# An adaLN block on eight cores: modulation and biases folded into the K, V, Q, G weights on chip

## The chip, the cores and the metric

The kernel runs on the 8 cores of one Trainium2 chip, four on each of two dies. All cores run one program on their own piece of the data and don't talk to each other. A core has TensorE (PE in the profile, its weight loads PEld), VectorE (DVE), ScalarE (ACT), GpSimd (POOL) and SyncE (SP), which here issues every DMA. Each engine works through its own list of instructions in the order written and stops where a semaphore is not yet high enough. The metric is the device time of the slowest core in microseconds, as a median over runs.

## What is computed

For each of two batches (2048 tokens, 256 channels) the reference computes a transformer block whose layer norms are modulated by a condition vector `c`:

```python
mod = silu(c) @ wmod                      # six vectors of 256: sa, ca, ga, sb, cb, gb
h = layernorm(x) * (1 + ca) + sa
x = x + ga * attention(h)
h = layernorm(x) * (1 + cb) + sb
x = x + gb * ffn(h)                       # ternary weights, silu(up) * gate, down
```

Attention is linear attention in chunks of 64 tokens over 16 heads: `q, k, v = h @ W.T + b`, a gate `sigmoid(h @ Wg.T + bg)`, rope and `elu + 1` on q and k, a running sum of `k v` over the chunks, and `gate * (q S) / (q Z)`, then the output projection. The magnitudes of `ga` and `gb` are held at 0.25 or more.

## The kernel before

**Tiling.** A core owns 512 tokens of one batch and also needs the running sum over all tokens ahead of them. So it normalises and projects 8 groups of 256 tokens: six of the prefix, for which only `k` is wanted, and its own two, which need `k`, `q`, `v` and `g`. `ORDER = (0, 1, 2, 6, 3, 4, 5, 7)` is the order of the groups, and k in the helpers below is a position in it. Ten units (eight `k`, two `q`) go through rope and `elu + 1`; two values and two gates are projected besides. Then come attention, the second norm and the FFN.

**A group's way, before.** DVE takes statistics (`tile_stats`, `mean_var`), POOL makes `1/std` and the offset (`norm_factors`), in batches: group 0, then 1 and 2, then 3 and 4, then 5 and 6, then 7. ACT normalises (`normalise`), PE transposes (`turn_rows`), ACT applies scale and shift out of PSUM into f32 (`modulate_first`), DVE casts to f16 (`norm_high`), and POOL subtracts to get the low half (`norm_low`; DVE for the first group). PE multiplies high by high, high by low and low by high for each of two token tiles and two channel halves, 12 matmuls in f16 (`project`), and adds the bias with two matmuls of `pick` and `bias_a`.

**A unit's way.** `rotate` on DVE (two multiplications out of PSUM), `add_rope` on POOL, `cut_above` on DVE, `exp` on ACT, `elu_one` on DVE. For the first five units it is this; later ones do the cut on ACT. `sum_prefix` on PE then multiplies the keys with the normalised rows.

**What sets the order.** Every list is written out by hand at the end of each engine's block. Three places matter here. On ACT, `sum_abs(n)` sums the magnitudes of one sixth of the FFN weights and waits for their load; the first stands ahead of `exp(0)`. On DVE, `second_columns()` waits for the second half of the modulation (`mod_columns(1)` on PE) and stands ahead of `elu_one(0)` and `tile_stats(4)`. On PE, `mod_columns(1)` and `gate_row()` stand ahead of the second unit. SP issues all loads back to back, and their order is the order of their data.

Of the kernel before, what the change touches and what calls it, by code (L numbers as in the profile page):

```python
# [57 lines left out]
K, V, Q, G = (slice(D * n, D * (n + 1)) for n in range(4))  # L58

# [11 lines left out]
S_G = 0.5 * S_W  # L71

# [19 lines left out]
def block_kernel(nc, x, small_t, rope_t, w_mod_a, w_mod_b, w_k, w_vqg, b_attn, w_out, b_out, w_up, w_gate, w_down,  # L92
                 mask_t, out):
    ctx = ExitStack()
    with ctx:
# [3 lines left out]
        def sem(name):  # L99
# [15 lines left out]
        s_n_row = sb("s_n_row", [1, P])  # L115
# [4 lines left out]
        cv_scale = sb("cv_scale", [P, DC])  # L120
# [16 lines left out]
        wv_bias = sb("wv_bias", [P, D])  # L137
# [65 lines left out]
        h32 = o[:].rearrange("p i s d -> p i (s d)").rearrange("p i (c t) -> p i c t", c=DC)  # L203
# [20 lines left out]
        ps_mod = [bank[b][:, 0:2 * DC].rearrange("p (c n) -> p c n", c=DC) for b in (7, 3)]  # L224
# [26 lines left out]
        n1_turned, h32_made, n1_hi_made, n1_lo_first, n1_lo_made = [  # L251
            sem(n) for n in ("n1_turned", "h32_made", "n1_hi_made", "n1_lo_first", "n1_lo_made")]
# [24 lines left out]
        rows_split = lambda k: (n1_lo_made, k) if k else (n1_lo_first, 1)  # L277
# [11 lines left out]
        def _(sp):  # L289
# [5 lines left out]
            load_x(ORDER[0])  # L295
            sp.wait_ge(ba_zeroed, 1)
            sp.dma_start(ba[::BIAS_ROWS // 2], b_attn.broadcast_to([2, 4 * D])).then_inc(s_ba, 16)
            sp.dma_start(wmod[:, :, 0:2 * D], chunked(w_mod_a)).then_inc(s_wmod_a, 16)
# [4 lines left out]
            sp.dma_start(rope[:], rope_t).then_inc(s_rope, 16)  # L303
            sp.dma_start(wf32[:, 0].rearrange("p (c e) -> p c e", c=DC), chunked(w_up)).then_inc(s_wf[0], 16)
            load_x(ORDER[3])
            sp.dma_start(wa32[:, :, D:4 * D], chunked(w_vqg)).then_inc(s_wvqg, 16)
            load_x(ORDER[4])
            sp.dma_start(wf32[:, 1].rearrange("p (c e) -> p c e", c=DC), chunked(w_gate)).then_inc(s_wf[1], 16)
            load_x(ORDER[5])
            sp.dma_start(mask[:], mask_t).then_inc(s_mask, 16)  # L310
            sp.dma_start(wf32[:, 2].rearrange("p (e d) -> p e d", e=EC), w_down.rearrange("(e p) d -> p e d", p=P)).then_inc(s_wf[2], 16)
            load_x(ORDER[6])
            load_x(ORDER[7])
            sp.dma_start(wo32[:], chunked(w_out)).then_inc(s_wo, 16)
# [11 lines left out]
        def _(pool):  # L326

            nc.gpsimd.memset(ba[:], 0.0).then_inc(ba_zeroed, 1)
            nc.gpsimd.memset(minus_half[:], -0.5).then_inc(const_made, 1)
            nc.gpsimd.memset(s_n_row[:], S_N).then_inc(const_made, 1)  # L330
            nc.gpsimd.memset(mean_mat[:], 1.0 / (D * E)).then_inc(const_made, 1)
            nc.gpsimd.memset(pick[:], 0.0).then_inc(picks_zeroed, 1)
            pool.wait_ge(picks_zeroed, 1)
            pool.wait_ge(const_made, 3)
            nc.gpsimd.memset(pick[0:1], S_N).then_inc(picks_made, 1)
            nc.gpsimd.memset(pick[BIAS_ROWS // 2:BIAS_ROWS // 2 + 1], S_N).then_inc(picks_made, 1)
# [3 lines left out]
            nc.gpsimd.memset(wv_sum[:, :, :, QF:QW], 1.0 / D).then_inc(const_made, 1)  # L340
# [20 lines left out]
            def norm_low(k):  # L361

                pool.wait_ge(n1_hi_made, k + 1)
                nc.gpsimd.tensor_tensor(n1_lo[:, ORDER[k]], h32[:, k % 2], n1_hi[:, ORDER[k]], ALU.subtract).then_inc(n1_lo_made, 1)  # L364
# [119 lines left out]
        def _(act):  # L484
# [58 lines left out]
            def modulate_first(k):  # L543
# [5 lines left out]
                if k >= 2:  # L549
                    act.wait_ge(*rows_split(k - 2))  # L550
# [912 lines left out]
```

## Time and profile before

| | us |
|---|---|
| runs shown | 121.34, 123.15, 124.21 (median 123.15) |
| profiled execution, span of its slowest core (core 1) | 120.9 |
| spans of the eight cores in it | 116.6 to 120.9 |
| PE, DVE, ACT, POOL busy on core 1 | 100.7, 87.6, 60.1, 70.8 |

The page gives the profiled execution's span, from first to last instruction of its slowest core, and no separate time for it; the lowest run is 0.4 us above that span and the median 2.25 us above it. Busy times are sums over the whole span. Times in rows are microseconds from the start of the core's span.

### The profile page before, as it was taken

Reading aid. Unit: us, or ns where it says so; the run is one execution under the profiler, and the core shown is the slowest. Engines: PE = TensorE matmul, PEld = TensorE weight load, DVE = VectorE, ACT = ScalarE, POOL = GpSimd, SP = SyncE. Lnnn points to the kernel's source line nnn. Section 1 sums busy time; section 2 is a strip of 40 time slices with the busy share of each in tenths; the row PEclk is TensorE's granted clock in tenths of the full one; section 3 lists DMA queues with packets and bytes.
Section 4 is the critical chain, followed back from the end, with each engine's and each line's share of the span. In section 5 each row is a group of like instructions: output and inputs, shape, how many; then the busy total and the mean of one; then the engine's idle time right before and its main releaser. Section 6 shows DMA issues by size and latency. Waiting matters only on the chain.

```text
span 120.9 us, 1996 instructions; the slowest of 8 cores (116.6 to 120.9 us)
## 1 busy us (share of the span) xinstructions
PE 100.7 (83%) x732; PEld 77.0 (64%) x732; DVE 87.6 (72%) x171; ACT 60.1 (50%) x104; POOL 70.8 (59%) x78
## 2 busy tenths in 40 slices
PE   0029989993999999996989939995899989999980
PEld 0029968561886677765657627882667867888860
DVE  0623928868998979999999997697779886042622
ACT  4305369294798568738401454746343563436300
POOL 7150425719337877585989939966691672316530
PEclk9999999987588888888888888888557888888888
DMA  3699998999910000000000000000000000000022
GB/s 82 130 320 262 295 296 224 309 340 288 296 58 3 0 0 5 0 0 0 0 3 0 5 0 0 0 5 0 0 0 0 5 3 0 0 0 0 5 87 87
DMA packets 5246, 9.40 MB, mean 78 GB/s; under 512 B 370, under 2 KB 2802, under 8 KB 5236
## 3 DMA queue, kind: packets, MB, share of 16 engines
q1 hardware_dynamic: 5236, 9.27, 25.5%
q8 instruction: 6, 0.10, 0.3%
q14 instruction: 4, 0.03, 0.1%
HBM read 8.74 MB, written 0.52 MB: 77 GB/s over the span
## 4 chain that ended last, share of the span: by engine, by line
PE 43%; DVE 21%; DMA 12%; issue 8%; SPq 7%; POOL 5%; ACT 3%; DVEq 0%; ACTq 0%; POOLq 0%
DMA x_sb<-in_x 12%; PE bank L1322 7%; PE bank L1323 7%; PE bank L1199 6%; PE bank L1343 3%; PE bank L1341 3%; PE bank L1154 3%; PE bank L1156 3%; PE bank L1158 3%; PE bank L1132 2%; DVE k_pre L925 2%; DVE k_pre L762 2%; DVE neg L742 2%; PE bank L1162 2%; DVE rot L740 2%
## 5 line engine op out<-in xcount | busy, mean ns | idle before, releaser
L1322 PE MATMUL bank<-n_hi,w 128*128 128x256 f16 x64 | 18.1, 319 | 0.1
L358 POOL TENSOR_TENSOR rot<-rot,neg 128x512 f32<-128x512 f32 x10 | 14.1, 1418 | 7.0 <-DVE neg L742 7.0
L1323 PE MATMUL bank<-n_lo,w 128*128 128x256 f16 x64 | 18.2, 320 | 0.0
L1154 PE MATMUL bank<-wa_hi,n_hi 128*128 128x256 f16 x56 | 16.9, 301 | 0.3 <-DVE n_lo L728 0.3
L1156 PE MATMUL bank<-wa_lo,n_hi 128*128 128x256 f16 x56 | 16.9, 302 | 0.0
L1158 PE MATMUL bank<-wa_hi,n_lo 128*128 128x256 f16 x56 | 16.9, 301 | 0.0
L1199 PE MATMUL bank<-k_pre,n 128*128 128x256 f32 x48 | 15.1, 472 | 1.6 <-DVE k_pre L762 1.6
L348 POOL TENSOR_TENSOR rstd<-var_s,minus_half 128x4 f32<-128x4 f32 (+1 forms) x5 | 5.9, 1183 | 14.0 <-DVE var_s L720 14.0
L425 POOL TENSOR_TENSOR hid_lo<-n 128x512 f16<-128x512 f32 x7 | 8.1, 1156 | 9.8 <-ACT n L623 9.8
L1199 PEld LDWEIGHTS bank<-k_pre,n 128*128 128x128 f32 x48 | 10.9, 239 | 4.5 <-DVE k_pre L762 2.3
L1094 PE MATMUL bank<-silu_c,wmod 128*128 128x1 f32 x32 | 5.4, 299 | 8.2 <-DMA wmod<-in_w_mod_a 8.2
L711 DVE BATCH_NORM_STATS2 stats<-x_sb 128x6 f32<-128x256 f32 x16 | 6.0, 415 | 8.2 <-DMA x_sb<-in_x 8.2
L364 POOL TENSOR_TENSOR n_lo<-o,n_hi 128x512 f16<-128x512 f32 x7 | 8.7, 1255 | 5.3 <-DVE n_hi L725 5.3
L943 DVE SCALAR_TENSOR_TENSOR n<-n,bank 128x512 f32<-128x512 f32 x8 | 5.5, 685 | 8.6 <-PE bank L1323 8.6
L410 POOL TENSOR_TENSOR wf<-wf,x_sb 128x1024 f32<-128x1024 f32 x4 | 10.8, 2708 | 0.0
L1094 PEld LDWEIGHTS bank<-silu_c,wmod 128*128 128x128 f32 x32 | 5.4, 261 | 8.2 <-DMA wmod<-in_w_mod_a 8.2
L594 ACT ACTIVATE n<-x_sb,offset,rstd 128x256 f32<-128x256 f32 x16 | 8.4, 591 | 4.1 <-POOL offset L352 4.1
L740 DVE TENSOR_TENSOR rot<-bank,rope 128x512 f32<-128x512 f32 x10 | 6.8, 684 | 2.9 <-PE bank L1162 2.8
L1322 PEld LDWEIGHTS bank<-n_hi,w 128*128 128x128 f16 x64 | 7.3, 113 | 2.2 <-POOL n_lo L420 0.5
L1343 PE MATMUL bank<-w,hid_lo 128*128 128x256 f16 x32 | 8.5, 305 | 0.0
L1341 PE MATMUL bank<-w,n 128*128 128x256 f16 x32 | 8.5, 305 | 0.0
L553 ACT ACTIVATE o<-bank,sa_low,ca_scale 128x256 f32<-128x256 f32 x12 | 5.9, 562 | 5.0 <-PE bank L1132 5.0
(143 smaller groups left out, 243.9 us busy)
## 6 DMA issues: line engine op xcount, KB each, us to landing
x_sb<-in_x SPq DMA_DIRECT2D x8, 256.0 KB, 11.4
wmod<-in_w_mod_b SPq DMA_DIRECT2D x1, 1024.0 KB, 11.3
wf<-in_w_up SPq DMA_DIRECT2D x1, 1024.0 KB, 13.0
wf<-in_w_gate SPq DMA_DIRECT2D x1, 1024.0 KB, 19.0
wf<-in_w_down SPq DMA_DIRECT2D x1, 1024.0 KB, 19.5
wa<-in_w_vqg SPq DMA_DIRECT2D x1, 768.0 KB, 15.2
wmod<-in_w_mod_a SPq DMA_DIRECT2D x1, 512.0 KB, 5.8
wa<-in_w_k SPq DMA_DIRECT2D x1, 256.0 KB, 6.3
```

The source lines that it names most:

```text
L358: nc.gpsimd.tensor_tensor(pairs(rot[:, u % 2]), pairs(rot[:, u % 2]), pairs(neg[:, u % 2])[:, :, ::-1], ALU.add)\
L410: nc.gpsimd.tensor_tensor(wf_cut[n], wf_cut[n], clipped[:, m % 3], ALU.subtract).then_inc(excess_made, 1)
L740: nc.vector.tensor_tensor(heads(rot[:, u % 2]), heads(ps[:, :]), rope[:, tiles(g), 0:DK].unsqueeze(2).broadcast_to([P, TILES, H, DK]), ALU ...
L1094: last = nc.tensor.matmul(dst[:, c, n:n + 1], wmod[:, kk, col:col + P], silu_c[:, kk:kk + 1], start=kk == 0, stop=kk == DC - 1)
L1154: nc.tensor.matmul(dst[:, s], n1_hi[:, g, c, toks], wa_hi[:, c, cols], start=s == 0 and c == 0, stop=False, skip_group_check=True)
L1156: nc.tensor.matmul(dst[:, s], n1_hi[:, g, c, toks], wa_lo[:, c, cols], start=False, stop=False, skip_group_check=True)
L1158: nc.tensor.matmul(dst[:, s], n1_lo[:, g, c, toks], wa_hi[:, c, cols], start=False, stop=False, skip_group_check=True)
L1199: last = nc.tensor.matmul(ps_m[:, c], n1[:, TILES * g + s, c * P:(c + 1) * P], k_pre[:, n % 2, s], start=n == 0 and s == 0 and c == 0, sto ...
L1322: nc.tensor.matmul(dst[:, e], w[:, c, ee], h2_hi[:, i, c], start=c == 0, stop=False)
L1323: last = nc.tensor.matmul(dst[:, e], w[:, c, ee], h2_lo[:, i, c], start=False, stop=c == DC - 1)
L1341: nc.tensor.matmul(ps_y2[i][s], hid_hi[:, i, e, toks], w_down3[:, e], start=e == 0 and (s == 0 or i == OG - 1), stop=False, skip_group_che ...
L1343: last = nc.tensor.matmul(ps_y2[i][s], hid_lo[:, i, e, toks], w_down3[:, e], start=False, stop=e == EC - 1, skip_group_check=True)
```

## The change

The modulated input `n * (1 + ca) + sa` times `W` plus `b` is rewritten as `n` times a scaled weight, with an offset. The weights themselves are changed on chip: row by row `W * (1 + ca)`, plus a row that carries `sa @ W + b`. That works because the normalised rows are stored with 1 added to each element (the `valid` term, now also for the core's own rows), so a constant row spread over the 256 channels comes out as the bias.

```diff
+OFFSETS = ((K, 3, 0), (V, 3, D), (QG, 6, 0))
 # PE
+            def sum_offsets(n):
+                cols, b, first = OFFSETS[n]
+                dst = bank[b][:, first:first + cols.stop - cols.start]
+                pe.wait_ge(sa_made, 1)
+                if n == 0:
+                    pe.wait_ge(s_wk, 16)
+                else:
+                    pe.wait_ge(s_wvqg, 16)
                 for c in range(DC):
+                    nc.tensor.matmul(dst, sa_rows[:, c], wa32[:, c, cols], start=c == 0 and first == 0, stop=False, skip_group_check=True)
...
+                nc.tensor.matmul(dst, pick[:], bias_a[:, cols], start=False, stop=True, skip_group_check=True).then_inc(offsets_summed, 1)
             def gate_row():
                 pe.wait_ge(s_wmod_b, 16)
                 pe.wait_ge(silu_spread, 1)
-                pe.wait_ge(shift_made, 1)
+                pe.wait_ge(wv_full, DC)
+                pe.wait_ge(wk_full, DC)
 # in project(), for each of the 14 projections
-                for s in range(TILES):
-                    last = nc.tensor.matmul(dst[:, s], pick[:], bias_a[:, cols], start=False, stop=True, skip_group_check=True)
 # DVE
+            def key_weights(c):
+                if c == 0:
+                    dve.wait_ge(offsets_summed, 1)
+                nc.vector.scalar_tensor_tensor(w_full(c, K), wa32[:, c, K], ca_scale[:, c:c + 1], offset_rows(0), ALU.mult, ALU.add)\
+                  .then_inc(wk_full, 1)
+            def norm_low(k):
+                dve.wait_ge(n1_hi_made, k + 1)
+                nc.vector.tensor_tensor(n1_lo[:, ORDER[k]], by_chunk(turn_bank["n", k]), n1_hi[:, ORDER[k]], ALU.subtract).then_inc(n1_lo_made, 1)
-            def value_weights():
-                nc.vector.tensor_scalar(cv_scale[:], ca_scale[:], S_O / S_N, None, ALU.mult).then_inc(wv_sum_made, 1)
...
 # ACT
-            def modulate_first(k):
...
+            def norm_high(k):
+                act.wait_ge(n1_turned, k + 1)
+                nc.scalar.activation(n1_hi[:, ORDER[k]], by_chunk(turn_bank["n", k]), ACT.Copy).then_inc(n1_hi_made, 1)
 # PE's list
+            keep_busy(10)
             mod_columns(0)
             turn_rows(0)
-            keep_busy(6)
+            sum_offsets(0)
+            keep_busy(3)
             project_unit(0, "k")
             turn_rows(1)
             turn_rows(2)
+            project_unit(1, "k")
+            project_unit(2, "k")
+            sum_offsets(1)
+            sum_offsets(2)
             mod_columns(1)
             gate_row()
-            project_unit(1, "k")
-            project_unit(2, "k")
-            sum_value_bias()
             turn_rows(3)
```

`value_weights`, `query_gate_weights` and the high and low halves are built in the same way for V (two pieces of 256 columns) and Q with G (two of 512); the high halves are cast on ACT, the low halves come from DVE for K and V and from POOL for Q and G. The seven `norm_low` of POOL are gone. `value_weights` moves from the middle of DVE's list to behind `rotate(1)`.

SP's list before, from the first load of rows on (name of the tile, then of the input; `wf` are the FFN weights, `wmod` the modulation's, `wa` those of attention):

```order
L291 DMA x_sb<-in_x 128x512
L297 DMA ba<-in_b_attn 2x1024
L298 DMA wmod<-in_w_mod_a 128x2x512
L299 DMA wa<-in_w_k 128x2x256
L291 DMA x_sb<-in_x 128x512 x2
L302 DMA wmod<-in_w_mod_b 128x2x1024
L303 DMA rope<-in_rope_t 128x512
L304 DMA wf<-in_w_up 128x2x1024
L291 DMA x_sb<-in_x 128x512
L306 DMA wa<-in_w_vqg 128x2x768
L291 DMA x_sb<-in_x 128x512
L308 DMA wf<-in_w_gate 128x2x1024
```

The same stretch of SP's list now:

```order
L295 DMA wmod<-in_w_mod_a 128x2x512
L297 DMA ba<-in_b_attn 2x1024
L291 DMA x_sb<-in_x 128x512
L299 DMA wa<-in_w_k 128x2x256
L291 DMA x_sb<-in_x 128x512 x2
L302 DMA rope<-in_rope_t 128x512
L303 DMA wa<-in_w_vqg 128x2x768
L291 DMA x_sb<-in_x 128x512 x3
L307 DMA wmod<-in_w_mod_b 128x2x1024
L291 DMA x_sb<-in_x 128x512 x2
L310 DMA wf<-in_w_up 128x2x1024
```

The first rows stand behind `w_mod_a`, `w_vqg` stands ahead of the fourth group's rows, and `w_mod_b` and `w_up` stand behind the sixth and the last group's.

ACT's list now, from the first normalisation to the fourth and fifth (L578 normalise, L487, L492 and L497 high halves of the weights, L538 norm_high, L516 sum_abs, L544 exp, L507 gate magnitudes):

```order
L578 ACTIVATE n<-x_sb,offset,rstd 128x256 x2
L487 ACTIVATE wa_hi<-wa 128x256 x2
L538 ACTIVATE n_hi<-bank 128x512
L578 ACTIVATE n<-x_sb,offset,rstd 128x256 x4
L538 ACTIVATE n_hi<-bank 128x512 x2
L516 ACTIVATE w,abs_sums<-wf 128x1024
L544 ACTIVATE neg<-neg 128x512
L492 ACTIVATE wa_hi<-wv_sum 128x256 x2
L497 ACTIVATE wa_hi<-wa 128x512 x2
L516 ACTIVATE w,abs_sums<-wf 128x1024
L507 ACTIVATE gates<-bank 128x512
L578 ACTIVATE n<-x_sb,offset,rstd 128x256 x4
```

The casts of V, Q and G stand where those of `weights_high` stood, but now wait for DVE; `sum_abs(0)` kept its place ahead of `exp(0)`.

DVE's list now, from the first low half to the weights (L783 key low halves, L724 and L726 rotate, L733 cut_above, L698 statistics, L823 and L824 second_columns, L746 elu_one, L790 and L803 the new V and QG weights):

```order
L712 TENSOR_TENSOR n_lo<-bank,n_hi 128x512 x2
L733 TENSOR_SCALAR neg<-rot 128x512
L698 BN_STATS stats<-x_sb 128x6 x2
L823 TENSOR_SCALAR cb_scale<-bank 128x2
L824 TENSOR_SCALAR sb_shift<-bank 128x2
L746 SCALAR_TENSOR_TENSOR k_pre<-rot,neg 128x512
L698 BN_STATS stats<-x_sb 128x6 x2
L705 BN_AGGR mv<-stats 128x2 x4
L707 TENSOR_SCALAR var_s<-mv 128x4
L724 TENSOR_TENSOR rot<-bank,rope 128x512
L726 TENSOR_TENSOR neg<-bank,rope 128x512
L790 SCALAR_TENSOR_TENSOR wv_sum<-wa,ca_scale,bank 128x4x64 x2
```

`second_columns` kept its place between the statistics of the fourth and of the fifth group, while what it waits for has moved behind two units and two offset sums on PE.

## Rows read from the trace of the kernel before

**Rows 1.** Spans and mean granted TensorE clock of cores 1, 3 and 4.

```profile
core 1: 120.9 us, clock 0.825
core 3: 120.8 us, clock 0.958
core 4: 117.2 us, clock 0.956
```

**Rows 2.** Stretches of core 1: length, then PE, PEld, DVE, ACT, POOL busy, clock, DMA.

```profile
30.00:45.00 15.00, 15.00 (x85) 11.30 (x84) 13.52 (x29) 11.29 (x24) 9.37 (x13) 0.74 0.23 76
60.00:75.00 15.00, 12.60 (x110) 9.04 (x109) 14.57 (x21) 4.32 (x8) 12.71 (x10) 0.81 0.01 2
27.00:30.00 3.00, 0.99 (x5) 0.43 (x3) 2.82 (x5) 1.48 (x4) 2.84 (x4) 0.80 0.95 296
30.00:33.00 3.00, 3.00 (x10) 2.41 (x9) 2.78 (x3) 2.34 (x6) 1.42 (x2) 0.50 0.96 305
```

**Rows 3.** DMA issues of core 1: KB, us from issue to landing.

```profile
wf<-in_w_up SPq DMA_DIRECT2D x1, 1024.0 KB, 13.0
x_sb<-in_x SPq DMA_DIRECT2D x1, 256.0 KB, 15.1
wf<-in_w_gate SPq DMA_DIRECT2D x1, 1024.0 KB, 19.0
```

**Rows 4.** Timeline of SP's issues: start, us taken (w_up, fifth group's rows, w_gate).

```profile
6.24 1.91 SPq L304 DMA_DIRECT2D wf<-in_w_up  x1
...
10.07 0.62 SPq L291 DMA_DIRECT2D x_sb<-in_x  x1
10.74 0.78 SPq L308 DMA_DIRECT2D wf<-in_w_gate  x1
```

**Rows 5.** Timeline of PE: modulation twice, first unit's start, gate row, bias, value bias.

```profile
8.20 3.58 PE L1094 MATMUL bank<-silu_c,wmod 128*128 128x1 f32 x16 [8.20 <-DMA wmod<-in_w_mod_a]
15.60 0.40 PE L1154 MATMUL bank<-wa_hi,n_hi 128*128 128x256 f16 x1 [0.31 <-DVE n_lo L728]
18.57 1.84 PE L1094 MATMUL bank<-silu_c,wmod 128*128 128x1 f32 x16
20.28 1.96 PE L1116 MATMUL bank<-wmod,silu_rows 128*128 128x512 f32 x4
25.29 0.43 PE L1162 MATMUL bank<-bias_a,pick 64*128 64x256 f16 x2
26.39 1.34 PE L1106 MATMUL bank<-wa,sa_rows 128*128 128x256 f32 x4
```

**Rows 6.** Timeline of DVE, ACT around the fourth and fifth groups.

```profile
28.54 0.68 DVE L740 TENSOR_TENSOR rot<-bank,rope 128x512 f32<-128x512 f32 x1
29.00 2.08 ACT L594 ACTIVATE n<-x_sb,offset,rstd 128x256 f32<-128x256 f32 x4 [1.52 <-POOL offset L352]
32.49 0.68 DVE L762 SCALAR_TENSOR_TENSOR k_pre<-rot,neg 128x512 f32<-128x512 f32 x1
```

**Rows 7.** The second `elu_one` (L762) on cores 3 and 4: timeline.

```profile
36.90 0.68 DVE L762 SCALAR_TENSOR_TENSOR k_pre<-rot,neg 128x512 f32<-128x512 f32 x1
...
32.67 0.68 DVE L762 SCALAR_TENSOR_TENSOR k_pre<-rot,neg 128x512 f32<-128x512 f32 x1
```

**Rows 8.** DVE of core 1, later stretch; last row core 3, the same L749.

```profile
45.29 1.14 DVE L725 CAST n_hi<-o 128x512 f16<-128x512 f32 x1 [0.38 <-ACT o L553]
46.95 1.38 DVE L749 TENSOR_SCALAR neg<-rot 128x512 f32<-128x512 f32 x1
59.20 1.12 DVE L804 TENSOR_SCALAR cv_scale<-ca_scale 128x2 f32<-128x2 f32 x1
60.36 1.26 DVE L811 SCALAR_TENSOR_TENSOR wv_sum<-wa,cv_scale,wv_bias 128x256 f32<-128x256 f32 x2
77.39 0.69 DVE L905 TENSOR_TENSOR o_lo<-bank,o_hi 128x512 f16<-128x512 f32 x1 [1.11 <-ACT o_hi L600]
...
34.60 0.43 DVE L749 TENSOR_SCALAR neg<-rot 128x512 f32<-128x512 f32 x1
```

More of the change, by code:

```diff
@@ L436, in _ @@
             add_rope(0)
-            norm_low(1)
-            norm_low(2)
             norm_factors(2)
@@ L441, in _ @@
             add_rope(2)
-            norm_low(3)
+            query_gate_low(0)
+            query_gate_low(1)
             norm_factors(3)
-            norm_low(4)
             norm_factors(4)
@@ L447, in _ @@
             add_rope(4)
-            norm_low(5)
-            norm_low(6)
             add_rope(5)
@@ L452, in _ @@
             add_rope(6)
-            norm_low(7)
             add_rope(7)
@@ L647, in _ @@
             exp(1)
-            modulate_first(3)
+            norm_high(3)
             sum_abs(2)
-            modulate_first(4)
+            norm_high(4)
             exp(2)
             sum_abs(3)
-            value_bias()
             sum_abs(4)
@@ L656, in _ @@
             normalise(6)
-            modulate_first(5)
-            modulate_first(6)
+            norm_high(5)
+            norm_high(6)
             exp(3)
@@ L663, in _ @@
             values(0)
-            modulate_first(7)
+            norm_high(7)
             exp(5)
@@ L981, in _ @@
             spread_shift()
-            key_weights_low()
-            norm_high(0)
+            key_weights(0)
+            key_weights(1)
+            norm_low(0)
+            key_weights_low(0)
+            key_weights_low(1)
             rotate(0)
-            norm_high(1)
-            norm_high(2)
+            norm_low(1)
+            norm_low(2)
             cut_above(0)
@@ L993, in _ @@
             rotate(1)
-            weights_low(0)
+            value_weights(0)
+            value_weights(1)
+            query_gate_weights(0)
+            query_gate_weights(1)
             rotate(2)
             cut_above(1)
-            weights_low(1)
+            value_weights_low(0)
+            value_weights_low(1)
             elu_one(1)
-            norm_high(3)
+            norm_low(3)
             tile_stats(5)
@@ L1002, in _ @@
             tile_stats(6)
-            norm_high(4)
+            norm_low(4)
             mean_var(3)
@@ L1011, in _ @@
             cut_above(3)
-            norm_high(5)
-            norm_high(6)
+            norm_low(5)
+            norm_low(6)
             elu_one(3)
@@ L1022, in _ @@
             elu_one(5)
-            norm_high(7)
+            norm_low(7)
             rotate(7)
@@ L1123, in mean_magnitudes @@
                 pe.wait_ge(second_made, 2)
-                nc.tensor.matmul(bank[3][:, 0:3], mean_mat[:], scale3[:], start=True, stop=True).then_inc(scale_sum, 1)
+                nc.tensor.matmul(bank[7][:, 0:3], mean_mat[:], scale3[:], start=True, stop=True).then_inc(scale_sum, 1)
             def turn(dst, src, rows_made=0):
@@ L1447 @@
         valid = np.zeros((P, SLOTS), np.float32)
-        valid[:, :first // P] = 1.0
+        valid[:, :first // P] = S_N
+        valid[:, (T - OWN) // P:] = S_N
         own = slice(first // P, (first + OWN) // P)
```

204 lines of the change are left out of this document (94 added, 110 removed).

## The prediction

> **What bounds the kernel now.** I read first the spans of the cores, then the busy times by stretch, then the loads with their landing, then the timeline of PE, ACT and DVE up to 43 us. In the middle DVE has no slack: 14.57 of 15 us from 60 to 75, and 13.52 from 30 to 45, where PE too has no idle time [rows 2]. So from about 30 us on, DVE's list decides, and what is late there arrives late at the end. The trace holds a test of this. Cores 3 and 4 have the same clock, 0.958 and 0.956, but spans of 120.8 and 117.2 us [rows 1]. Core 3 reaches its second `elu_one` at 36.90, core 4 at 32.67 [rows 7]: 4.23 us late there, 3.6 late at the end, so 85% of a delay at that place gets through. Core 1 is there at 32.49 [rows 6]. I therefore ask when the changed kernel gets to this `elu_one`, and what DVE has left to do behind it.
>
> Ahead of it the loads lead. Their order is their data's order. `w_up` lands at 6.24 + 13.0 = 19.2, the fifth group's rows at 10.07 + 15.1 = 25.2, `w_gate` at 10.74 + 19.0 = 29.7 [rows 3, 4], and `w_mod_a` at 8.20, when its first matmul starts [rows 5]. Adding up the sizes in issue order, 849 KB are in at 8.2, 3,921 at 19.2, 5,201 at 25.2 and 6,225 at 29.7. I take these times for the same sums of KB in the new order.
>
> **The start.** The first rows now stand behind `w_mod_a`: again 849 KB, so 8.2 instead of 4.1. `silu` is made on DVE behind their statistics, at 9.1, so `mod_columns(0)` runs from 9.1, not 8.2. It took 3.58 us the first time, after PE had idled, and 1.84 the second time, after work [rows 5]. Ten products now run from about 1 to 6 us, but then PE idles again until 9.1, so I take 3.58: 12.7. Modulation on DVE (0.6), statistics and variance of the next two groups (1.4) and `spread_shift` (0.3) give 14.95, against 13.85 before.
>
> The Trainium skill ("TensorE: Matmul & The Clock Gate", Part 1, The HAM clock gate) says that PE is throttled by default and that activity releases it, which the two durations bear out. If the ten products did keep it released, 1.84 would hold here; the third group's rows, which land at 12.2 in both orders, then set `spread_shift` to 13.85, and the sum below would be 1.1 us less.
>
> Now comes a chain that wasn't there. The offset sum for K takes 1.34 as the value bias did [rows 5] and 0.2 for its bias matmul: 16.5. Two scaled key weights on DVE, 0.4 each: 17.35. The second cast on ACT, 0.4, and behind it `norm_high(0)`, 0.6: 18.35. `norm_low(0)` reads PSUM and costs what L905 does, 0.69 [rows 8]: 19.05. Two low halves of the keys, 0.4 each: the first unit starts at 19.85, before at 15.60 [rows 5]. That is 4.2 us, partly given back, because units 1 and 2 no longer wait for `mod_columns(1)` and the gate row: the first unit ends at 21.55, rotate (two multiplications, 1.28) at 22.9, `norm_low(1)` at 23.6, where unit 1 starts (22.08 before).
>
> **Two doors.** PE then does units 1 and 2 (1.4 each: 26.4), the V offsets (1.34 + 0.2: 27.9), those of Q and G (two f32 matmuls of 512 columns as in the gate row, 1.96 [rows 5], and 0.3: 30.1) and only then `mod_columns(1)` (1.84: 31.9). DVE stands in `second_columns()` until then; before it passed there at 22.88. `w_mod_b` itself is in by then: 4,433 KB, 21.6. The other door is ACT's: `sum_abs(0)` stands ahead of `exp(0)` and waits for `w_up`, now at 5,969 KB, so at 25.2 + 4.5 x 768/1024 = 28.6 instead of 19.2; with 1.25 for the sum and 0.63 for `exp(0)` the elu may start at 30.5. The later door counts, 31.9. Taking away one leaves the other 1.4 us behind it.
>
> From 31.9 on DVE: two small operations 0.2, elu 0.69, statistics 0.75, variance 0.6 (34.15), rotate 1.28 (35.4), two V weights 0.82, two QG weights 1.38 (37.6). ACT's casts wait for these: 38.2. Then `sum_abs(1)` 1.25 (39.4) and the gate magnitudes 0.6. So the fourth and fifth groups are normalised from 40.0, before from 29.00. That takes 2.08 [rows 6], `exp(1)` behind it 0.63: **the second elu starts at 42.7 instead of 32.49, 10.2 us late.** The earlier landing of the fourth to sixth rows (3,409 KB, 18 us) is worth nothing, since DVE stands ahead of their statistics.
>
> **What is gone behind it.** (1) The V weights leave the middle of DVE's list: from the start of L804 at 59.20 to the next operation at 61.55, both behind POOL's long operations, 2.35 us [rows 8]. (2) Five casts of some 0.41, one of them 1.14, become subtractions of 0.69 out of PSUM: +0.3 x 4 - 0.45 = +0.65. For that POOL loses five subtractions of 1.2 us. L749 took 1.38 beside one of them at 46.95, and 0.43 on core 3 where POOL was quiet [rows 8]; two such meetings vanish, -1.5. Together -0.9. (3) The bias matmuls: 28 of them, a pair 0.43 [rows 5] and 0.2 of gap, 14 x 0.6 = 8.8 us of PE, against 3.2 us of new offset sums beyond the old value bias. Nearly all of it lies beside DVE's work. On the path I count 0.55, DVE's one wait for a projection after 30 us, and 0.4 for the values of the second own group: -0.9. (4) ACT saves 0.4 a group and waits for others anyway: 0.
>
> **The sum.** With the whole delay getting through, 10.2 - 2.35 - 0.9 - 0.9 = +6.05. With 85% of it, 8.7 - 4.15 = +4.5. I take the middle, +5.3, on a span of 120.9. The median of the runs is 2.25 above that span; I leave this as it is: 123.15 + 5.3 = **128.5 us**. A measurement of this kernel tells about 2% from no change, so faster means below 120.7 and slower above 125.6.
>
> **Rival 1, faster: the doors don't hold DVE.** If the two doors opened at about 26, because loads and PE's first units run ahead of my walk, only part of the first 4.2 us would be left, some 1.5 at the second elu; with -4.15 behind it and another 2 from less contention with POOL the time is 123.15 - 4.7 = 118.5. For it speaks that PE has 5.6 us less to do where it had none idle, 30 to 45. Against it: `mod_columns(1)` stands behind seven pieces of PE work that I have priced from rows, and both doors would have to move by 4 us or more. It decides from a second elu at about 35. Chance 0.12.
>
> **Rival 2, within 2%: POOL's room gives most of it back.** L804, an operation on two columns, took 1.12 us and L749 up to three times its time on core 3 [rows 8]; such waits for POOL are on DVE's path all the way from 43 to 71. I count about 8 us of them there by the excess over the shortest duration of their kind, value weights included. If POOL's 6 us less cut them by half more than I took, and 85% of the delay gets through, it is 123.15 + 1.5 = 124.6. Against it: POOL's remaining work, rope and FFN weights, is what most of them wait for. Chance 0.17.
>
> **Rival 3, slower still: PE falls to its slow clock.** After 2 us without work, at 27 to 30, the granted clock was 0.50 for the next 3 us, 1.2 GHz, against 0.8 around it [rows 2]. Now PE stands in `gate_row()` from 31.9 until the V weights are there at 36.3, and again until 40.6. If that costs 2 us more than the one low stretch of before: 130.5. Chance 0.15. The Trainium skill (the same page, "HAM oscillation") says that an idle PE is throttled again and each burst behind a wait starts cold; by that rule the time is this rival's, and the row after 27.7 agrees with it, with one such stretch for one wait.
>
> That the change does not do what it says, that bias matmuls stay or the lists don't move, is excluded by the lists.
>
> **How the numbers follow.** My forecast 0.56, rival 3 0.15, rival 2 0.17, rival 1 0.12. Slower than 2% is the forecast and rival 3, 0.71; same 0.17; faster 0.12. The forecast's own range is 126.5 to 130: 4.5 less the warm start's 1.1 below, and 6.05 with some later landing above. Eight in ten must reach rival 2 and rival 3 and half of what lies between rivals 1 and 2: 121.5 to 132.
>
> **What would show it.** Right: the second `elu_one` at 41 to 44 on core 1; DVE idle for 5 us or more ahead of `second_columns`, released by PE; ACT waiting for the DMA of `w_up` until 27 to 30; PE idle 4 us ahead of the gate row, released by DVE; the first unit at 19 to 20; DVE 95% busy again from 45 us on; L749's later rows nearer 0.43. Wrong: `w_up` landing before 24, or the fourth group normalised before 35. The sum fails even with these right if DVE, from the second elu to the end, needs much less than the 88.4 us of before (120.9 - 32.49) less 5.

## The result and the profile after

The changed kernel takes 130.5 us (median of 5 runs, 129.9 to 133.8) against 123.15: slower, with a ratio of 1.068 and a 95% interval of 1.056 to 1.080. The forecast was 128.5, with a range of 121.5 to 132.0. In two of the five executions, 133.06 and 133.79, two cores were granted a lower TensorE clock than the rest (0.749 and 0.760 on cores 6 and 7 in the profiled one, 133.06), so the ratio leaves executions in such a state out, of either kernel, which is why it is not 130.5 / 123.15 = 1.060, and what follows is read from cores 0 to 5.

Spans and mean granted clock of the changed kernel's cores, as in [rows 1]:

```profile
core 0: 128.7 us, clock 0.841
core 1: 126.2 us, clock 0.865
core 2: 128.8 us, clock 0.841
...
core 7: 131.2 us, clock 0.760
```

Rows are those of core 1, as before. Core 1 of the changed kernel by stretch, columns as in [rows 2]:

```profile
30.00:45.00 15.00, 9.37 (x32) 5.39 (x31) 8.37 (x23) 7.49 (x15) 6.91 (x7) 0.69 0.25 69
45.00:60.00 15.00, 14.17 (x103) 11.84 (x102) 14.14 (x34) 11.18 (x22) 6.37 (x9) 0.97 0.01 2
60.00:75.00 15.00, 11.44 (x111) 9.14 (x110) 13.98 (x23) 5.84 (x11) 11.35 (x10) 1.00 0.00 1
```

From 30 to 45 us, where DVE had been busy 13.52 us and PE all 15, DVE is now busy 8.37 and PE 9.37, and no engine more than 9.4: every engine waits for another. From 45 on DVE is nearly full again (14.14 of 15). The timeline of DVE on core 1 says where it waits:

```profile
8.28 0.75 DVE L698 BATCH_NORM_STATS2 stats<-x_sb 128x6 f32<-128x256 f32 x2 [8.28 <-DMA x_sb<-in_x]
...
17.34 0.87 DVE L777 SCALAR_TENSOR_TENSOR wa<-wa,ca_scale,bank 128x256 f32<-128x256 f32 x2 [2.49 <-PE bank L1116]
...
32.92 0.16 DVE L823 TENSOR_SCALAR cb_scale<-bank 128x2 f32<-128x2 f32 x1 [6.59 <-PE bank L1098]
33.06 0.68 DVE L746 SCALAR_TENSOR_TENSOR k_pre<-rot,neg 128x512 f32<-128x512 f32 x1
...
44.15 0.69 DVE L746 SCALAR_TENSOR_TENSOR k_pre<-rot,neg 128x512 f32<-128x512 f32 x1 [3.63 <-ACT neg L544]
```

The third row is `second_columns()`: an operation of 0.16 us in front of which DVE stands for 6.59 us, released by the modulation's matmuls (L1098). The last row is the second `elu_one`, at 44.15; before it was at 32.49 [rows 6]. The timeline of ACT around it:

```profile
28.75 1.06 ACT L516 ACTIVATE w<-wf 128x1024 f32<-128x1024 f32 x1 [4.13 <-DMA wf<-in_w_up]
...
36.64 0.81 ACT L492 ACTIVATE wa_hi<-wv_sum 128x256 f16<-128x256 f32 x2 [6.22 <-DVE wv_sum L790]
...
41.04 0.60 ACT L507 ACTIVATE gates<-bank 128x512 f32<-128x512 f32 x1 [1.02 <-PE bank L1126]
41.54 2.06 ACT L578 ACTIVATE n<-x_sb,offset,rstd 128x256 f32<-128x256 f32 x4
```

ACT waits for `w_up` (28.75), for DVE's V weights (36.64) and for PE's gate row (41.04), and normalises the fourth and fifth groups at 41.54 instead of 29.00 [rows 6]. And PE's timeline, with the wait in brackets:

```profile
9.23 3.54 PE L1098 MATMUL bank<-silu_c,wmod 128*128 128x1 f32 x16 [3.92 <-DVE silu_c L967]
14.90 2.08 PE L1112 MATMUL bank<-wa,sa_rows 128*128 128x256 f32 x4 [1.15 <-DVE sa_rows L761]
20.69 0.27 PE L1164 MATMUL bank<-wa_hi,n_hi 128*128 128x256 f16 x1 [1.93 <-DVE wa_lo L783]
...
27.53 1.03 PE L1112 MATMUL bank<-wa,sa_rows 128*128 128x256 f32 x4
30.94 1.95 PE L1098 MATMUL bank<-silu_c,wmod 128*128 128x1 f32 x16
...
37.25 3.75 PE L1126 MATMUL bank<-wmod,silu_rows 128*128 128x512 f32 x4 [4.37 <-DVE wv_sum L790]
```

The first unit starts at 20.69 (15.60 before, [rows 5]). An offset sum of the same shape takes 2.08 at 14.90 (K) and 1.03 at 27.53 (V), and the gate row takes 3.75 against 1.96 before. Two stretches of core 1 give the granted clock in the gate row and in the busy stretch ahead:

```profile
37.20:41.10 3.90, 3.75 (x4) 1.18 (x4) 3.32 (x7) 2.61 (x6) 2.22 (x2) 0.50 0.00 0
27.20:30.90 3.70, 3.70 (x15) 1.74 (x12) 0.00 (x0) 1.67 (x3) 0.00 (x0) 1.00 0.94 300
```

0.50 is 1.2 GHz, 1.00 is 2.4 GHz. Ahead of the gate row PE had stood 4.37 us.

Median over cores 0 to 5 of four places in the timeline (start of the first and the second `elu_one`, of the state's update on DVE, and the span's end):

| us | before | after | |
|---|---|---|---|
| first `elu_one` | 23.65 | 34.74 | +11.1 |
| second `elu_one` | 32.58 | 45.64 | +13.1 |
| state's update | 68.44 | 78.31 | +9.9 |
| end | 117.5 | 127.05 | +9.55 |

So the loss is complete at the second elu. From there to the state's update 3.2 us come back, and 0.3 behind it.

The metric moves less than the median core, +7.35, and the reason lies in the kernel before. In its profiled execution cores 0, 1, 6 and 7 had a mean granted clock of 0.824 to 0.834. In three of the four sets of experiments below every core of the kernel before had 0.907 or more, and it took 119.6 to 120.1 us (medians). The changed kernel took 129.9 us when it was run again, and versions that keep its stop took 129.5 to 130.3. Against 120.1 the loss is about 10 us, a ratio near 1.08, which agrees with the median core's +9.55.

### The profile page after: what moved, and what is told of

The parts are those of the page before. It is cut to its first block and busy times, and to the rows that moved or that the text cites. A ratio compares the mean times of both kernels' runs of the same rounds, so it can differ in the third digit from the quotient of the medians.

```text
span 131.2 us, 1965 instructions; the slowest of 8 cores (126.2 to 131.2 us)
## 1 busy us (share of the span) xinstructions
PE 105.2 (80%) x727; PEld 82.3 (63%) x727; DVE 85.7 (65%) x174; ACT 56.9 (43%) x98; POOL 64.0 (49%) x72
## 5 line engine op out<-in xcount | busy, mean ns | idle before, releaser
L357 POOL TENSOR_TENSOR rot<-rot,neg 128x512 f32<-128x512 f32 x10 | 14.9, 1490 | 15.8 <-DVE neg L726 15.8
L1205 PE MATMUL bank<-k_pre,n 128*128 128x256 f32 x48 | 15.8, 493 | 1.4 <-DVE k_pre L746 1.4
L1205 PEld LDWEIGHTS bank<-k_pre,n 128*128 128x128 f32 x48 | 11.7, 253 | 3.7 <-DVE k_pre L746 1.6
L698 DVE BATCH_NORM_STATS2 stats<-x_sb 128x6 f32<-128x256 f32 x16 | 6.0, 415 | 9.1 <-DMA x_sb<-in_x 9.1
L578 ACT ACTIVATE n<-x_sb,offset,rstd 128x256 f32<-128x256 f32 x16 | 8.4, 590 | 7.1 <-POOL offset L351 7.1
L1078 PE MATMUL bank<-mean_mat 128*128 128x128 f32 x42 | 9.4, 392 | 1.3 <-POOL mean_mat L328 1.0
L409 POOL TENSOR_TENSOR wf<-wf,x_sb 128x1024 f32<-128x1024 f32 x4 | 10.3, 2584 | 0.0
L1098 PE MATMUL bank<-silu_c,wmod 128*128 128x1 f32 x32 | 6.0, 316 | 4.4 <-DVE silu_c L967 4.4
L1078 PEld LDWEIGHTS bank<-mean_mat 128*128 128x128 f32 x42 | 8.4, 294 | 1.7 <-POOL mean_mat L328 1.0
L1164 PEld LDWEIGHTS bank<-wa_hi,n_hi 128*128 128x128 f16 x56 | 6.1, 109 | 4.6 <-DVE n_lo L712 3.4
L1098 PEld LDWEIGHTS bank<-silu_c,wmod 128*128 128x128 f32 x32 | 5.8, 281 | 5.0 <-issue 5.0
## 6 DMA issues: line engine op xcount, KB each, us to landing
wf<-in_w_gate SPq DMA_DIRECT2D x1, 1024.0 KB, 17.4
```

What stands on the lines that cost most here:

```text
L357: nc.gpsimd.tensor_tensor(pairs(rot[:, u % 2]), pairs(rot[:, u % 2]), pairs(neg[:, u % 2])[:, :, ::-1], ALU.add)\
L409: nc.gpsimd.tensor_tensor(wf_cut[n], wf_cut[n], clipped[:, m % 3], ALU.subtract).then_inc(excess_made, 1)
L1078: nc.tensor.matmul(bank[b][:, 0:P], mean_mat[:], mean_mat[:], start=True, stop=True)
L1098: last = nc.tensor.matmul(dst[:, c, n:n + 1], wmod[:, kk, col:col + P], silu_c[:, kk:kk + 1], start=kk == 0, stop=kk == DC - 1)
L1164: nc.tensor.matmul(dst[:, s], n1_hi[:, g, c, toks], wa_hi[:, c, cols], start=s == 0 and c == 0, stop=False, skip_group_check=True)
L1205: last = nc.tensor.matmul(ps_m[:, c], n1[:, TILES * g + s, c * P:(c + 1) * P], k_pre[:, n % 2, s], start=n == 0 and s == 0 and c == 0, sto ...
```

## The experiments

Theory (T): the loss is DVE's stop in `second_columns()`, a consumer left in its place while its producer moved, plus the new chain at the start; a delay at the "doors" (the places where DVE and ACT wait ahead of the first elu) reaches the end whole. Rivals: (R1) ACT's wait for `w_up` or the load order as such makes the loss; (R2) PE's low clock does. The runs came in four sets, each timed beside the kernel before on the same chip, whose median there was 120.13 (the first four), 120.05 (the next four), 122.44 (three) and 119.64 (the last); ratios are to that.

Ratios of different sets can't be set side by side as they are. In the third set some cores of the kernel before had a clock of 0.82 to 0.85 in six of eight executions, as in the first comparison, and there the changed kernel, run again unaltered, was at 1.060 (129.94 us). In the other three sets every core of the kernel before had 0.907 or more; 129.94 us against 120.1 would be 1.08. So across sets the times are compared, and ratios only inside one. "Median second elu" below is over the eight cores of the profiled execution (45.5 in the changed kernel, 32.6 before).

**Both doors moved.** `second_columns()` behind the third elu, `sum_abs(0)` behind `exp(0)`.

```diff
 # DVE's list
             tile_stats(3)
-            second_columns()
...
             elu_one(2)
+            second_columns()
 # ACT's list
-            sum_abs(0)
             exp(0)
+            sum_abs(0)
```

> The changed kernel with second_columns() moved behind elu_one(2) on DVE and sum_abs(0) moved behind exp(0) on ACT. Theory (two doors, 1.4 to 3 us apart, hold DVE's list, and what is late at the second elu_one is late at the end): the first elu_one runs at about 27 instead of 33, the fourth and fifth groups are normalised at 35.5 instead of 41.5, since the offset sums and the gate row on PE now set it, the second elu_one at 38 instead of 44.2 on core 1; 124.2 us. Rival (DVE's wait there is idle time that the rest has room for, and the loss comes from the added work on PE and DVE): 129 to 130.5.

Measured: 124.83 us, ratio 1.039 (1.033 to 1.045). The median second elu comes at 39.3.

**DVE's door alone** (the first half of that diff).

> The changed kernel with only second_columns() moved behind elu_one(2). Two doors: ACT's door, w_up at 28.7 and then exp(0) at 29.8, now holds the first elu_one at 30.4 instead of 33.1, and the gate row starts without a long idle time of PE, so it takes about 2 us instead of 3.75; the second elu_one at 40.4 instead of 44.2; 126.6 us. If the DVE door were the only one, this would equal the kernel with both doors open (124.2). If neither matters: 130.5.

Measured: 124.26, ratio 1.035 (1.030 to 1.040), no worse than with both: the expected loss from ACT's door did not appear. The median second elu comes at 39.3, 6.2 us earlier than in the changed kernel, and the time is 5.7 us below the 129.94. Rows of core 1, DVE, PE and ACT:

```profile
28.14 0.69 DVE L746 SCALAR_TENSOR_TENSOR k_pre<-rot,neg 128x512 f32<-128x512 f32 x1 [0.53 <-ACT neg L544]
...
40.01 0.69 DVE L746 SCALAR_TENSOR_TENSOR k_pre<-rot,neg 128x512 f32<-128x512 f32 x1 [2.30 <-ACT neg L544]
...
33.78 3.09 PE L1126 MATMUL bank<-wmod,silu_rows 128*128 128x512 f32 x4
...
36.91 0.60 ACT L507 ACTIVATE gates<-bank 128x512 f32<-128x512 f32 x1 [1.72 <-PE bank L1126]
```

The first elu now starts at 28.14, held only 0.53 us by `exp(0)`. What decides the second is PE: two offset sums, the modulation and the gate row in a row, until 36.9, where ACT waits 1.72 us before it may normalise.

**ACT's door alone** (the second half).

> The changed kernel with only sum_abs(0) moved behind exp(0) on ACT. Two doors with DVE's the later one: no change, 130.5 us, although exp(0) runs 3.5 us earlier; the first elu_one stays at 33. If the late landing of w_up were what costs the time: 125 to 127.

Measured: 130.26, ratio 1.078 (1.069 to 1.087): nothing gained. DVE on core 1:

```profile
33.53 0.16 DVE L823 TENSOR_SCALAR cb_scale<-bank 128x2 f32<-128x2 f32 x1 [6.49 <-PE bank L1098]
...
44.60 0.69 DVE L746 SCALAR_TENSOR_TENSOR k_pre<-rot,neg 128x512 f32<-128x512 f32 x1 [1.46 <-ACT neg L544]
```

DVE's wait of 6.5 us and the late second elu are as in the changed kernel. As far as R1 blames ACT's door, it falls: on one chip the kernels that kept DVE's stop are at 1.078 (this one) and 1.080 (the next one), and those without it at 1.035 and 1.039.

**The changed kernel with the loads of before.** SP's list alone goes back to that of before (both are shown with the change):

```diff
 # SP's list
-            sp.dma_start(wmod[:, :, 0:2 * D], chunked(w_mod_a)).then_inc(s_wmod_a, 16)
...
             load_x(ORDER[0])
+            sp.dma_start(wmod[:, :, 0:2 * D], chunked(w_mod_a)).then_inc(s_wmod_a, 16)
...
+            sp.dma_start(wf32[:, 0].rearrange("p (c e) -> p c e", c=DC), chunked(w_up)).then_inc(s_wf[0], 16)
             load_x(ORDER[3])
```

> The changed kernel with the loads in the order of before. Theory: the load order itself costs little, since the chain offset sum, new weights, cast, low half and PE's order keep DVE at its door: only the first rows land 4 us earlier and spread_shift comes 0.7 to 1.1 us earlier; 129.2 us, the second elu_one near 43. Rival (the loads are the loss, since w_up lands 9 us and w_mod_b 6 us later in the new order): 124 or less.

Measured: 129.47, ratio 1.080 (1.074 to 1.086), as expected of T. `w_up` is summed from 24.43 instead of 28.75 on core 1, `mod_columns(0)` starts at 7.99, and the second elu still stands at 43.93. The loads are not what holds it.

**The kernel before with the new loads,** the reverse of that edit.

> The kernel before with only the loads in the new order. Theory: this kernel's lists pass their doors early, so here the late w_up and w_mod_b do hold them: sum_abs(0) waits to 28, exp(0) and the first elu_one come at 30.4 instead of 23, the second elu_one at about 37.5 instead of 32.5, and all of it arrives at the end: 5 us, 1.04 times before. If only 85% gets through, 1.035. Rival (the load order alone is harmless in both kernels, as it was in the changed one): 1.00 to 1.01.

Measured: 123.89, ratio 1.036 (1.032 to 1.040). Rows of core 1, PE, ACT and DVE:

```profile
21.85 3.58 PE L1094 MATMUL bank<-silu_c,wmod 128*128 128x1 f32 x16 [3.40 <-DMA wmod<-in_w_mod_b]
...
27.88 1.06 ACT L524 ACTIVATE w<-wf 128x1024 f32<-128x1024 f32 x1 [7.95 <-DMA wf<-in_w_up]
...
29.58 0.69 DVE L762 SCALAR_TENSOR_TENSOR k_pre<-rot,neg 128x512 f32<-128x512 f32 x1 [3.89 <-ACT neg L560]
```

There the late `w_up` does hold: ACT waits 7.95 us for it, and DVE 3.89 for ACT. Median second elu +3.9, state's update +3.9, time +3.84: the delay goes through whole. So the order of loads costs 3.6% where nothing else is late, and nothing that these runs show where DVE is held longer by something else. The two costs don't add.

**The kernel before without its 28 bias matmuls.** It leaves the biases out of K, V, Q and G.

```diff
 # project(), and the wait for bias_lo
-                for s in range(TILES):
-                    last = nc.tensor.matmul(dst[:, s], pick[:], bias_a[:, cols], start=False, stop=True, skip_group_check=True)
```

> The kernel before without its 28 bias matmuls (the biases of K, V, Q, G are left out). Theory (they lie beside DVE's work but for two places): 0.9 us less, 0.99 times before. Rival (PE bounds the stretch from 30 to 60 us, where it had no idle time): 3 us or more less, 0.975 or lower.

Measured: 119.33, ratio 0.9965 (0.9934 to 0.9996), 0.05 to 0.8 us less. In the kernel before, what the fold removes from PE was worth about 0.4 us: PE had this work beside DVE's, not ahead of it.

**PE kept at work ahead of the gate row.** Eighteen more products in the wait.

```diff
             mod_columns(1)
+            keep_busy(18)
             gate_row()
```

> The changed kernel with 18 products of mean_mat ahead of the gate row, where PE waits 4.4 us for the V weights. Theory (PE's clock falls in that wait and the gate row then takes 3.75 instead of 2 us, of which ACT waits for 1): the gate row takes about 2 us, the fourth group is normalised 1 us earlier, and 1 us of 130.5 is gone (ratio 1.06 against about 1.07). If the clock does not matter: no change; if the products run past the wait: 1 us more.

Measured: 129.5, ratio 1.081 (1.072 to 1.090). PE on core 1:

```profile
31.49 5.89 PE L1078 MATMUL bank<-mean_mat 128*128 128x128 f32 x36
37.22 1.88 PE L1126 MATMUL bank<-wmod,silu_rows 128*128 128x512 f32 x4
```

The gate row took 1.88 instead of 3.75, but the products ran some 1.3 us past the end of the wait (its 4.37 us would have ended at 35.9), so, counted from the first elu, the row ended only 0.6 earlier; from the first to the second elu it is 10.44 instead of 11.09. In the time nothing shows: the two versions above that kept the stop and the slow gate row took 129.5 and 130.3. The mechanism of R2 is real, its size on the path is 0.6 us here, and the expected 1.06 was missed.

**Lists fitted to the new producers.** The first 45 us of the lists of POOL, ACT, DVE and PE are written anew; the core of it:

```diff
 # ACT's list
             norm_high(2)
-            sum_abs(0)
+            normalise(3)
+            normalise(4)
             exp(0)
...
+            sum_abs(0)
+            normalise(5)
+            normalise(6)
             sum_abs(1)
             gate_magnitudes()
-            normalise(3)
-            normalise(4)
...
 # DVE's list
             key_weights(1)
+            tile_stats(3)
             norm_low(0)
             key_weights_low(0)
             key_weights_low(1)
+            tile_stats(4)
+            mean_var(2)
             rotate(0)
...
             elu_one(2)
+            second_columns()
 # PE's list
             project_unit(2, "k")
-            sum_offsets(1)
-            sum_offsets(2)
-            mod_columns(1)
-            gate_row()
             turn_rows(3)
-            sum_prefix(0)
+            sum_offsets(1)
             turn_rows(4)
+            sum_offsets(2)
+            mod_columns(1)
+            sum_prefix(0)
+            gate_row()
             sum_prefix(1)
```

> The changed kernel, same arithmetic and same loads, with the lists of the first 45 us written anew: statistics of groups 4 and 5 in DVE's idle time around the key weights, second_columns() behind the third elu_one, normalise(3) and (4) ahead of exp(0), turn_rows(3) and (4) between the offset sums, mod_columns(1) and the gate row behind them, sum_abs(0) behind exp(2). Theory (the loss is where the new waits stand, and the fold itself saves 3 us in the middle): the second elu_one at 34 to 36 with more work already done ahead of it, the state's update at 66 instead of 68.6; 0.98 times before. Rival (the chain of offset sum, new weights, cast and low half, and the added DVE work, cost the time wherever the lists stand): 1.02 or more.

Measured: 123.08, ratio 1.030 (1.026 to 1.034). The median second elu comes at 35.9, 9.6 us earlier than in the changed kernel. The time falls by 6.9 us, 5%, but not below before, and 5.7 of the 6.9 had come from DVE's door alone. Behind the second elu DVE stood again on core 1, 2.12 us at 44.73 (for PE) and 0.99 at 50.93 (for ACT). The expected 0.98 was missed by 0.05; 1.02 or more is what the rival recorded with it had said, that the longer chain and DVE's added work cost the time wherever the lists stand. This run doesn't refute it.

**The front alone.** In the changed kernel, `condition()` goes ahead of `tile_stats(0)` and `spread_shift()` right behind `modulation()`; and the changed kernel again, unaltered.

```diff
 # DVE's list
-            tile_stats(0)
             condition()
+            tile_stats(0)
             mean_var(0)
...
             modulation()
+            spread_shift()
             tile_stats(2)
             mean_var(1)
-            spread_shift()
```

> The changed kernel with condition() ahead of the first statistics and spread_shift() right behind modulation() on DVE, nothing else. Theory (the chain from mod_columns(0) over the offset sum to the first unit is on the path, and so is everything behind it up to the second elu_one): mod_columns(0) starts when w_mod_a lands, at 6.6 instead of 9.2, the K offset sum 1.2 to 1.9 us earlier, since the first group's transposes on PE then set it, and all of it arrives at the end: 0.012 less than the ratio of the changed kernel on this chip. Rival (the doors behind have slack for that): no change.

> The changed kernel once more, beside the next two on one chip, as their yardstick: 1.07 to 1.08 times before.

Measured: 128.78, ratio 1.049 (1.036 to 1.063), beside 129.94, 1.060 (1.055 to 1.065). The two intervals overlap, but both ratios are to the same runs of before, so that says little: all four executions of the front kernel (127.6 to 129.4 us) lie below all five of the unaltered one (129.7 to 131.1), by 1.2 us in the medians, 0.011 in the ratio where 0.012 was expected. Where it was gained is not shown: in the two profiled executions the median K offset sum starts 0.5 us earlier and the median second elu is at 44.2 against 44.45. PE, cores 0 and 2 of the front kernel:

```profile
5.94 1.95 PE L1098 MATMUL bank<-silu_c,wmod 128*128 128x1 f32 x16 [0.53 <-DMA wmod<-in_w_mod_a]
...
7.31 3.57 PE L1098 MATMUL bank<-silu_c,wmod 128*128 128x1 f32 x16 [1.69 <-DMA wmod<-in_w_mod_a]
```

**Lists and front together,** with the normalisation and statistics of the later groups and the gate magnitudes also drawn forward.

```diff
 # ACT's list, against the fitted one
-            sum_abs(1)
             gate_magnitudes()
-            sum_abs(2)
-            sum_abs(3)
-            sum_abs(4)
+            sum_abs(1)
             norm_high(5)
             norm_high(6)
-            exp(3)
             normalise(7)
-            sum_abs(5)
+            sum_abs(2)
+            exp(3)
+            sum_abs(3)
+            sum_abs(4)
             exp(4)
+            sum_abs(5)
```

> The kernel with the lists fitted (1.030) plus the front edit, and with the statistics and normalisation of groups 6 to 8 and the gate magnitudes placed earlier, where DVE still stood 2.1, 0.5 and 1.0 us and PE 3.0 us. Theory (the fold saves 3 us in the middle once no wait eats it): 1.5 us from the front and 2 of the 3.6 us of stalls, 0.998 to 1.005 times before. Rival (the folded front is too long by itself): 1.02.

Measured: 120.73 and 121.49 us; three executions of 125.5 to 127.3, in each of which two cores had a clock of 0.755 to 0.804, are left out, and there is no interval. The kernel before took 120.35 to 122.99 beside it, but the one execution of these with every core above 0.92 is the 120.35, and in the other sets it took 119.6 to 120.1. So this version is at most level with before, and more likely about 1% above it. DVE and PE on core 1:

```profile
16.27 0.87 DVE L777 SCALAR_TENSOR_TENSOR wa<-wa,ca_scale,bank 128x256 f32<-128x256 f32 x2 [2.01 <-PE bank L1116]
...
34.52 1.64 DVE L746 SCALAR_TENSOR_TENSOR k_pre<-rot,neg 128x512 f32<-128x512 f32 x1
...
50.12 0.16 DVE L835 TENSOR_REDUCE scale<-abs_sums 128x3 f32<-128x6 f32 x1 [1.62 <-ACT w L516]
...
6.13 3.57 PE L1098 MATMUL bank<-silu_c,wmod 128*128 128x1 f32 x16 [0.50 <-DMA wmod<-in_w_mod_a]
```

The second elu is at 34.52 on core 1, still 2.0 behind [rows 6], and a new wait of 1.62 us has come up at 50.12, since the magnitude sums were put back too far on ACT.

**Rows first.** On top of that, the first group's rows loaded and turned ahead of the modulation, and two magnitude sums moved up.

```diff
+            load_x(ORDER[0])
             sp.dma_start(wmod[:, :, 0:2 * D], chunked(w_mod_a)).then_inc(s_wmod_a, 16)
 # PE
-            mod_columns(0)
             turn_rows(0)
+            keep_busy(2)
+            mod_columns(0)
+            keep_busy(2)
             sum_offsets(0)
```

> The kernel of the lists and the front, with the first group's rows loaded ahead of the first modulation weights, turned by PE ahead of the modulation's columns, two products ahead of these and two behind them, and the first two magnitude sums on ACT moved into its wait ahead of the third exponential. In the run before this one the first rows landed at 8.7, PE stood 3.4 us until they were normalised, its offset sum of K took 1.91 at the slow clock and the first unit started at 19.6; DVE stood 1.6 us for the last magnitude sum at 50. If the start is a chain of waits as read, the rows land at 4.1 as in the first kernel, the offset sum starts by 12.5 (14.0), the first unit by 17.5, the second elu_one by 33.5 on core 1 (34.5), DVE's wait at 50 is gone, and the time falls by 2 to 3 us: 118.5, ratio to before 0.965 to 0.985. If from 30 us on DVE's own list binds whatever comes earlier, the start's gain is lost in its waits and the ratio stays at 0.99 to 1.00.

Measured: 122.15, ratio 1.018 (1.011 to 1.025): a miss, and no faster than the 120.73 and 121.49 of the kernel that it builds on. The second elu of core 1 stands at 36.48, not at 33.5. ACT and PE on core 1:

```profile
7.50 1.06 ACT L502 ACTIVATE bias_a<-ba 64x1024 f16<-64x1024 f32 x1 [4.09 <-DMA ba<-in_b_attn]
8.47 1.08 ACT L578 ACTIVATE n<-x_sb,offset,rstd 128x256 f32<-128x256 f32 x2
...
9.20 1.09 PE L1142 MATMUL bank<-small,n 128*128 128x128 f32 x4 [3.56 <-ACT n L578]
...
10.93 3.41 PE L1098 MATMUL bank<-silu_c,wmod 128*128 128x1 f32 x16
15.32 2.08 PE L1112 MATMUL bank<-wa,sa_rows 128*128 128x256 f32 x4
```

The rows landed by 4.5 (DVE's statistics started on them at 4.50), but ACT's `bias_high()` stands ahead of `normalise(0)` and waited 4.09 us for the biases. PE waited for ACT, and the modulation, now behind it, started at 10.93 instead of 6.13. It is the fault of the change itself once more: a step was moved without asking what stands ahead of its producer in line. DVE's wait for the last magnitude sum stayed too (1.61 us at 52.07). That loading the rows first shortens the start was thus not shown.

## Why the prediction was right, and where it was wrong

**Direction and cause: right.** DVE's stop in `second_columns()`, released by PE, is there with 6.59 us, and taking it away alone brings the time from 129.9 to 124.3 us. The first rows landed at 8.28 (forecast 8.2), `w_up` at 28.75 (28.6), `mod_columns(0)` took 3.54 (3.58), and the door opened at 32.92 (31.9). On core 1 the sizes added up in issue order thus carried over to the new order within 0.2 us. Over the eight cores the first rows landed between 7.76 and 9.64 and `w_up` between 26.5 and 28.75, so a walk along one core has about 1 us of play. (3,409 KB are in at 17.4 by the prediction's own figures, not at 18; nothing rests on it.) Two of its signs were missed narrowly: the first unit came at 20.69, not by 20, and the second `elu_one` at 44.15, not by 44.

**The step "85% of a delay gets through": wrong.** It rested on cores 3 and 4, 4.23 late at the elu and 3.6 at the end [rows 1, 7]. At the state's update core 3 was still 3.98 late. In the changed kernel cores 1 and 2 are 2.41 apart at the second elu, 2.46 at the state's update and 2.6 at the end, and with the new loads in the kernel before +3.9 at the elu became +3.84 of time. All of a delay at that place arrives, within some 0.3 us. Of the 0.6 us that I read as slack, 0.4 lay behind the state's update, and there the cores differ by as much anyway: from it to the end core 3 needed 48.5 us, cores 2, 4 and 5 48.9 and core 1 52.3.

**The term "10.2 us late": too small.** On core 1 it is 11.7. The offset sum for K took 2.08, not 1.34, since PE had waited 3.92 us ahead of the modulation and 1.15 ahead of the sum, and ran at a granted clock of 0.50, 1.2 GHz; that and the start gave 0.84 at the first unit (20.69, forecast 19.85) and 1.0 at the door. The gate row took 3.75, not 1.96, and ACT waited 1.02 for it. The median of cores 0 to 5 is 13.1, because the first rows landed later on four of the six (up to 9.64, on core 0), and on all six but core 1 the first unit began with matmuls of up to 0.42 us where core 1 had 0.27. Rival 3 had the gate row right, at 0.6 us on the path by the run that kept PE at work instead of the 2 it was given; the rest of its 130.5 is this term and the last one. The Trainium skill ("TensorE: Matmul & The Clock Gate", Part 1, "HAM oscillation") says that an idle PE is throttled again and the burst behind the wait starts cold; the gate row agrees, 3.75 behind the wait and 1.88 behind other work.

**"Taking away one door leaves the other 1.4 behind": wrong.** ACT's door cost nothing when DVE's was away (1.035 against 1.039 with both). `exp(0)` held the elu 0.53 us on core 1, and behind it PE's sequence of offset sums, modulation and gate row decided anyway. The missed step was to ask what is late next when one door goes.

**"What is gone behind it", 4.15: nearly.** 3.2 us by the state's update (3.25 forecast for V weights and POOL) and 0.3 behind it. The 0.9 for PE was too much: without the bias matmuls the kernel before gained 0.4. The 1.5 us counted for L749 came as forecast: behind the second elu its three rows on core 1 took 0.94, 1.48 and 1.38 us before, 3.80 together, and those of its counterpart now take 2.30. Two of them are at the forecast 0.43, and one, beside POOL's `add_rope`, still takes 1.47. DVE of core 1:

```profile
46.02 0.41 DVE L733 TENSOR_SCALAR neg<-rot 128x512 f32<-128x512 f32 x1
...
54.42 1.47 DVE L733 TENSOR_SCALAR neg<-rot 128x512 f32<-128x512 f32 x1 [0.39 <-POOL rot L357]
...
57.61 0.42 DVE L733 TENSOR_SCALAR neg<-rot 128x512 f32<-128x512 f32 x1
```

**The number: by luck.** Core 1 alone came 11.7 us later to the second elu and ended 5.3 us later, exactly the forecast, but 3.4 of what came back lies behind the state's update, where its granted clock had been 0.77 (68 to 121 us) and is 0.90 now (77 to 126); the other five cores ended 6.1 to 12.2 later. I had added a delay to the one core whose own lateness came behind the elu. That two errors met helped the total: the loss was some 10 us where I had 5.3, and the base of 123.15 was some 3 us above what the kernel before takes with no core at the lower clock. With all cores at 0.907 or more the same +5.3 would have given about 125.4 for a kernel that takes 130. The slowest core of an eight-core kernel is another core after such a change, and its delay has to be read on all of them.

**What stays open.** With the lists fitted the second elu is still 3 us later than before in the median, and the time 3 us above it. The chain modulation, K offsets, key weights, casts stands ahead of the first unit (19.6 on core 1 with lists and front, 15.60 before), and no run here took it away, so it is the likely rest of the loss, not the shown one. Nor were the fitted lists run with the loads of before, whose order cost 3.6% in the kernel that had no other delay. No version beat the kernel before.

## What to carry to other kernels

When a change moves a producer, look on every in-order engine for its consumer and for what stands behind it: an operation of 0.16 us held DVE for 6.59, and nearly all of such a delay arrived at the end. Removing work that lies beside the bound is worth little (28 matmuls, 0.4 us), so a fold that buys it with a longer chain at the start has to be priced by that chain. Look first for the one operation that stops an engine: moving `second_columns()` brought 5.7 us back, and writing the other lists anew around it 1.2 more. And look at the clocks of the base before taking a ratio: here the same changed kernel is 6% or 8% slower, by the clock of the runs beside it.

## What the runs showed of the hardware

PE's matmuls can take twice as long: the gate row took 3.75 us at a granted clock of 0.50 and 1.88 behind other work. A wait alone doesn't tell which it will be. In the front kernel the same 16 matmuls of `mod_columns(0)` took 1.95 us on five cores, behind waits of 0.53 to 1.34 us, and 3.57 on three, behind 1.22 to 1.69; with lists and front core 1 had 3.57 behind a wait of only 0.50, and core 5 had 1.95 behind 1.61. Longer waits go either way too: 2.07 us behind 2.21 with the old loads (core 5), 2.59 behind 2.92 with ACT's door alone (core 3), 3.54 behind 3.92 in the changed kernel. With rows first the matmuls took 3.41 behind 1.7 us of other matmuls, which had a wait of 3.56 ahead of them.

The clock column doesn't settle it at the start of a span. While core 2 of the front kernel needed 3.57 us it reads 1.00, as on core 0, which needed 1.95, and it reads 1.00 in the kernel before where these matmuls took 3.58. The durations of the work ahead say more. The opening products (`keep_busy(10)`, from 1.0 us on) of these two kernels took 4.63 or 4.64 us on each of the five cores that then had 3.57 behind less than 1.8 us. On six cores they took less, 4.29 to 4.58, and there the 16 matmuls took 1.95 behind waits up to 1.09; on two more, 4.14 and 3.85, they took 3.02 and 3.53 behind waits of 2.11 and 2.35. On the last three cores the opening products took 4.63 or 4.64, and the 16 matmuls still took 1.95. So where PE had already sped up it stayed fast over a short wait; what decides in the other case, these traces don't show.

DVE's f32 `cut_above` of 128x512 took 0.41 to 0.43 us alone and 1.37 to 1.48 beside operations of POOL; the subtraction out of PSUM that took the casts' place took 0.67 to 0.69 in the changed kernel.
